# A four-layer graph network on one core: 35 gathers a group in place of 36, another decoding of the search keys, and another order of steps in layer 0

## What was changed

A group's slots become 33 and 2 packed ones: the third level of neighbours is served in six blocks, not seven, and 52 rows of it go to a packed slot (12 spills in place of 11). The blocks stand in another order (`ORDER`), and the part below `CUT` is two blocks (7 slots) where it was three (8 slots). Decoding takes the powers of two from the bits of the float key itself, and for groups 0 and 3 it is done in two halves of four tiles. The table of layer 0 is written behind the eighth tile of the matrix, where it was behind the seventh. The last group of layer 0 gathers into the matrix's own buffers. After the last tile the steps stand in another order: half of the turn back of group 1 (`back_a1`) before the last group's sort and the other behind it, `score2` and `weigh2` earlier, and the sum over lone rows of group 3 (`lone_c3`) behind `weigh3`.

```diff
-SERVED = [8, 8, 7, 5, 3, 2, 1]
+SERVED = [8, 8, 6, 5, 3, 2, 1]
...
-SPILL = [(7, 88, 0, 0), (8, 40, 0, 88),
-         (9, 20, 1, 0), (10, 8, 1, 20), (11, 6, 1, 28), (12, 4, 1, 34), (13, 4, 1, 38), (14, 4, 1, 42), (15, 4, 1, 46),
-         (4, 48, 1, 50), (6, 24, 1, 98)]
+SPILL = [(7, 76, 0, 0), (8, 38, 1, 0),
+         (9, 20, 1, 38), (10, 8, 1, 58), (11, 4, 1, 66), (12, 4, 1, 70), (13, 2, 1, 74), (14, 2, 1, 76), (15, 2, 1, 78),
+         (2, 52, 0, 76), (4, 34, 1, 80), (6, 14, 1, 114)]
...
+ORDER = [0, 5, 1, 2, 3, 4, 6, 7]
+DEPTH = [sum(n > GT - 1 - ORDER[c] for n in SERVED) for c in range(GT)]
...
-RUNS = [(7, 8), (6, 7), (5, 6), (3, 5), (1, 3), (0, 1)]
+RUNS = [(7, 8), (6, 7), (4, 6), (3, 4), (2, 3), (1, 2), (0, 1)]
...
-CUT = 3
-FIRST = 5
+CUT = 2
+FIRST = 4
...
-DVE_AFTER = {7: ["decode0", "classes0"], 8: ["rank0"], 9: ["index0", "lone_a0"], 10: ["turn0"], 11: ["lone_b0"], 12: ["pack0"], 14: ["lone_d0"],
+DVE_AFTER = {3: ["half_decode0"], 7: ["rest_decode0", "classes0"], 8: ["rank0"], 9: ["index0", "lone_a0"], 10: ["turn0"], 11: ["lone_b0"], 12: ["pack0"], 14: ["lone_d0"],
...
-             27: ["weigh1"], 28: ["pack2", "split1"], 29: ["splitb1"], 30: ["lone_d2"],
-             31: ["decode3", "classes3", "rank3", "index3", "lone_a3", "norm1", "turn2", "lone_b3", "score2", "weigh2", "pack3", "turn3",
-                  "lone_d3", "split2", "splitb2", "score3", "weigh3", "norm2", "split3", "splitb3",
+             27: ["weigh1"], 28: ["pack2", "half_decode3", "split1"], 29: ["splitb1"], 30: ["lone_d2"],
+             31: ["rest_decode3", "classes3", "rank3", "index3", "lone_a3", "score2", "pack3", "weigh2", "turn2", "split2", "splitb2", "norm1",
+                  "lone_b3", "turn3", "score3", "weigh3", "norm2", "split3", "splitb3", "lone_d3",
                   "late_score3", "late_weigh3", "late_split3", "late_splitb3", "norm3"]}
...
-            31: ["back1", "places3", "permute3", "lone_a3", "packs3", "score2", "weigh2", "lone_c3", "back2", "score3", "weigh3", "back3",
-                 "late_weigh3", "late_back3"]}
+            31: ["back_a1", "places3", "permute3", "packs3", "back_b1", "score2", "weigh2", "lone_a3", "back_a2", "back_b2", "score3", "weigh3",
+                 "lone_c3", "late_weigh3", "back_a3", "back_b3", "late_back3"]}
...
-             31: ["split1", "norm1", "lone_b3", "score2", "split2", "score3", "norm2", "split3", "late_score3", "late_split3", "norm3"]}
+             31: ["split1", "score2", "split2", "norm1", "lone_b3", "score3", "norm2", "split3", "late_score3", "late_split3", "norm3"]}
...
-                if t == 6:
+                if t == GT - 1:
                     sp.wait_ge(scores_made, 1)
...
-                if g >= 2:
-                    pool.wait_ge(returned, (g - 1) * HALVES)
+                if g == 2:
+                    pool.wait_ge(returned, HALVES)
...
+            def decode(g, lo, hi):
+
+                ts = slice(lo, hi)
+                keys, power, rest_of = found[:, ts, :], f_bits[:, ts, :], f_rest[:, ts, :]
+                dve.wait_ge(searched, g * GT + hi)
+                do(V.tensor_copy(column[:, ts, :], keys))
+                do(V.tensor_single_scalar(exponent[:, ts, :], keys.bitcast(I32), 23, op=ALU.logical_shift_right)); after()
+                do(V.tensor_single_scalar(column[:, ts, :], column[:, ts, :], (1 << KEY_SHIFT) - 1, op=ALU.bitwise_and))
+                do(V.tensor_single_scalar(power, exponent[:, ts, :], 23, op=ALU.logical_shift_left)); after()
+                do(V.tensor_tensor(rest_of, keys, power.bitcast(F32), ALU.subtract))
+                do(V.scalar_tensor_tensor(edge[:, ts, 0, :], exponent[:, ts, :], float(FOLDED), column[:, ts, :], ALU.mult, ALU.add)); after()
+                do(V.tensor_single_scalar(exponent[:, ts, :], f_rest_i[:, ts, :], 23, op=ALU.logical_shift_right)); after()
+                do(V.scalar_tensor_tensor(edge[:, ts, 1, :], exponent[:, ts, :], float(FOLDED), column[:, ts, :], ALU.mult, ALU.add)); after()
```

More of the change, by code:

```diff
@@ L35 @@
 LANES = GT * P
-SERVED = [8, 8, 7, 5, 3, 2, 1]
+SERVED = [8, 8, 6, 5, 3, 2, 1]
 DIRECT = len(SERVED)
-SPILL = [(7, 88, 0, 0), (8, 40, 0, 88),
-         (9, 20, 1, 0), (10, 8, 1, 20), (11, 6, 1, 28), (12, 4, 1, 34), (13, 4, 1, 38), (14, 4, 1, 42), (15, 4, 1, 46),
-         (4, 48, 1, 50), (6, 24, 1, 98)]
+SPILL = [(7, 76, 0, 0), (8, 38, 1, 0),
+         (9, 20, 1, 38), (10, 8, 1, 58), (11, 4, 1, 66), (12, 4, 1, 70), (13, 2, 1, 74), (14, 2, 1, 76), (15, 2, 1, 78),
+         (2, 52, 0, 76), (4, 34, 1, 80), (6, 14, 1, 114)]
 NSPILL = len(SPILL)
 NPACK = 2
-DEPTH = [sum(n > GT - 1 - c for n in SERVED) for c in range(GT)]
-RUNS = [(7, 8), (6, 7), (5, 6), (3, 5), (1, 3), (0, 1)]
+ORDER = [0, 5, 1, 2, 3, 4, 6, 7]
+DEPTH = [sum(n > GT - 1 - ORDER[c] for n in SERVED) for c in range(GT)]
+RUNS = [(7, 8), (6, 7), (4, 6), (3, 4), (2, 3), (1, 2), (0, 1)]
 assert all(len({DEPTH[c] for c in range(lo, hi)}) == 1 for lo, hi in RUNS)
-CUT = 3
-FIRST = 5
+CUT = 2
+FIRST = 4
 FIRST_SLOT = {}
@@ L73, in spill_chunk @@
 def spill_chunk(k):
-    return GT - 1 - served(k)
+    return ORDER.index(GT - 1 - served(k))
 def capacity(k):
@@ L134, in steps_after @@
         yield step[:-1], int(step[-1])
-AT = {0: 0, 5: 1, 6: 2, 7: 3, 1: 4, 2: 5, 3: 6, 4: 7}
-SPANS = {(0, GT): [(0, 4), (4, 8)], (CUT, GT): [(1, 4), (6, 8)], (0, CUT): [(0, 1), (4, 6)]}
+AT = {4: 0, 5: 1, 6: 2, 7: 3, 0: 4, 1: 5, 2: 6, 3: 7}
+SPANS = {(0, GT): [(0, 4), (4, 8)], (CUT, GT): [(0, 4), (6, 8)], (0, CUT): [(4, 6)]}
 PARTS = 3
@@ L195, in gat @@
         def gat(layer, g, width):
-            if layer == 0 or g < 2:
+            if layer == 0 and g < G - 1 or g < 2:
                 region = big[:, (g % 2) * GS * W0:(g % 2) * GS * W0 + GS * width]
             else:
-                region = work[:, (g - 2) * GS * W0:(g - 2) * GS * W0 + GS * width]
+                at = 0 if layer == 0 else (g - 2) * GS * W0
+                region = work[:, at:at + GS * width]
             return region.rearrange("p (s f) -> p s f", f=width)
@@ L250, in gnn_kernel @@
         pos_i = sb("pos_i", [P, 2, GT], I32)
+        moved = sb("moved", [P, 3, GT], F32)
         index = sb("index", [P, G, GT, DIRECT], I32)
@@ L332, in gnn_kernel @@
         ps_wa = banks[6][:, F:F + 2]
-        OWN_AT = {3: 0, 4: 1, 5: 2, 6: 3, 7: 4, 0: 5, 1: 6, 2: 7}
+        OWN_AT = {2: 0, 3: 1, 4: 2, 5: 3, 6: 4, 7: 5, 0: 6, 1: 7}
         def ps_own(c, n=1):
@@ L882, in permute @@
                     for t in range(GT):
-                        last = mm(ps_perm[:, c, :], sel[:, t, c * P:(c + 1) * P], data[:, g * GT + t, :], start=(t == 0), stop=(t == GT - 1))
+                        last = mm(ps_perm[:, c, :], sel[:, t, ORDER[c] * P:(ORDER[c] + 1) * P], data[:, g * GT + t, :], start=(t == 0), stop=(t == GT - 1))
                 last.then_inc(permuted, 1)
@@ L937, in add_runs @@
                         rows = got[:, FIRST_SLOT[first]:FIRST_SLOT[first] + n * depth, 0:F].rearrange("p (c k) f -> p c k f", c=n)
-                        opens = (first, end) in (runs(lo, hi)[0], (3, 5)) if lo else whole is None
+                        opens = (first, end) in (runs(lo, hi)[0], (3, 4)) if lo else whole is None and first == 1
                         late = layer > 0 and hi_all < GT
-                        if late:
-                            opens = first == 1
-                        closes = lo == 0 and (first == 0 and layer > 0 or first == 1 and not late)
+                        closes = first == 0 and layer > 0
                         for k in range(depth):
@@ L954, in sums @@
                             last = mm(ps_total(c), to_row[:, i, :], got[:, PACK_SLOT + SPILL[i][2], 0:F], start=False,
-                                      stop=(lo > 0 and c in (SPILLED[0], SPILLED[1]) and i == spilled[-1]))
+                                      stop=((c == SPILLED[1] or lo > 0 and c == SPILLED[0]) and i == spilled[-1]))
                     whole = lo == 0
@@ L962, in sums, with turn_back @@
                 last.then_inc(totals_ready, 1)
-            def turn_back(b):
+            def turn_back(b, halves):
                 _, g, lo, hi = BATCHES[b]
@@ L969, in turn_back @@
                 pe.wait_ge(split_made, b + 1)
-                for j in range(HALVES):
+                for j in halves:
                     if g and hi == GT:
@@ L1014, in _ @@
                         sums(G, W0)
-                    elif step == "back":
-                        turn_back(g)
+                    elif step in ("back_a", "back_b"):
+                        turn_back(g, [step == "back_b"])
                     elif step == "late_back":
-                        turn_back(G)
+                        turn_back(G, range(HALVES))
             pe.wait_ge(flag_made, 1)
@@ L1038, in _ @@
                         for t in range(GT):
-                            last = mm(ps_own(c)[:, 0, :], sel32[:, t, c * P:(c + 1) * P], ranked[:, g * GT + t, 0:F], start=(t == 0), stop=(t == GT - 1))
```

(32 more changed lines are left out.)

## The computation

```python
x = _layernorm(x + _L0_gnn_ref(adj, x, L0_gnn_attn), axis=-1)     # softmax over neighbours of leaky_relu(s_i + s_j), times x
x = _layernorm(x + _L1_gnn_ref(x, adj), axis=-1)                  # maximum over the neighbours' rows, 0 without neighbours
x = _layernorm(x + _L2_gnn_ref(x, adj), axis=-1)                  # the same
x = _layernorm(x + _L3_gnn_ref(x, adj, L3_gnn_W, L3_gnn_a), axis=-1)  # h = x @ W, softmax over neighbours, times h
```

## Where the time went without the edit

| what | before |
|---|---|
| median of 3 runs | 975.54 us (974.81 to 977.52) |
| the profiled execution's own time | 973.68 us |
| its span in the trace | 972.0 us |
| GpSimd busy | 581.8 us, 60% |
| VectorE busy | 496.4 us, 51% |
| TensorE busy (matmul) | 456.5 us, 47% |
| ScalarE busy | 245.4 us, 25% |
| share of GpSimd in the chain that ended last | 38% |
| share of TensorE in that chain | 22% |
| share of "issue" in that chain | 16% |

### Profiler output for the unedited kernel

One profiled execution on the slowest core, in us unless ns is written; L12 is line 12 of the kernel. 1 busy time (PEld: TensorE's weight loads), 2 busy tenths in 40 slices (PEclk: granted clock), 3 DMA queues, 4 the chain that ended last, 5 costly groups with the idle time before them and its releaser, 6 DMA issues.

```text
span 972.0 us, 10391 instructions
## 1 busy us (share of the span) xinstructions
PE 456.5 (47%) x3676; PEld 388.8 (40%) x3688; DVE 496.4 (51%) x1645; ACT 245.4 (25%) x374; POOL 581.8 (60%) x662
## 2 busy tenths in 40 slices
PE   1546759839458556234526003221215005093857
PEld 0213428628447556234526002221215005093757
DVE  5449485894881633566675506153443013558171
ACT  5757555652110320001010101020202005142220
POOL 4203777377275007777777477777773777777750
PEclk9777969969669887657667655555555657596967
DMA  9999998952122002233232222222211222223220
GB/s 361 423 420 422 389 382 325 325 176 54 25 59 42 23 23 48 65 63 65 63 77 53 54 54 65 62 67 60 76 51 44 54 54 53 55 64 66 53 60 25
DMA packets 36983, 119.02 MB, mean 122 GB/s; under 512 B 10680, under 2 KB 22720, under 8 KB 32576
## 3 DMA queue, kind: packets, MB, share of 16 engines
q1 hardware_dynamic: 17664, 79.29, 20.7%
q0 software_dynamic: 18688, 38.83, 18.1%
q10 hardware_dynamic: 576, 0.20, 0.1%
HBM read 107.67 MB, written 10.60 MB: 122 GB/s over the span
## 4 chain that ended last, share of the span: by engine, by line
POOL 38%; PE 22%; issue 16%; DVE 14%; DMA 8%; ACT 2%; SPq 0%; ACTq 0%; DVEq 0%; POOLq 0%
POOL big L638 25%; POOL work L638 14%; PE bank L944 6%; DMA work<-in_adj_dram 5%; PE bank L977 4%; PE bank L1078 4%; PE bank L1007 2%; PE bank L861 2%; PE bank L954 2%; DMA big<-table,index 1%; DVE big L1335 1%; DVE sel_mem L1335 1%; DVE sel_mem L1253 1%; DVE moments L1466 1%; DVE sel_mem L1327 1%
## 5 line engine op out<-in xcount | busy, mean ns | idle before, releaser
L638 POOL DMA_INDIRECT big<-table,index x348 | 340.8, 979 | 210.6 <-issue 104.5
L638 POOL DMA_INDIRECT work<-table,index x212 | 200.5, 946 | 64.6 <-issue 64.6
L725 ACT ACTIVATE work<-work 128x4096 bf16<-128x4096 uint32 x32 | 115.6, 3614 | 66.9 <-PE bank L861 38.9
L1039 PE MATMUL bank<-ranked,sel_mem 128*128 128x128 f32 x512 | 66.6, 299 | 94.5 <-DVE sel_mem L1520 94.5
L710 ACT ACTIVATE deviation<-variance 128x5 f32<-128x5 f32 (+2 forms) x32 | 6.5, 204 | 401.5 <-DVE variance L1471 401.5
L1039 PEld LDWEIGHTS bank<-ranked,sel_mem 128*128 128x128 f32 x512 | 65.8, 214 | 95.5 <-DVE sel_mem L1520 95.5
L861 PE MATMUL bank<-work,fold_w 128*128 128x512 bf16 x244 | 72.9, 450 | 1.3 <-issue 0.9
L944 PE MATMUL bank<-big,shifts 128*128 128x128 f32 (+1 forms) x324 | 56.3, 337 | 19.1 <-ACT big L798 10.6
L920 PE MATMUL bank<-dst_parts,shifts_bf 128*128 128x3 bf16 x88 | 3.6, 167 | 129.5 <-DVE dst_parts L1166 129.5
L1530 DVE TENSOR_REDUCE big<-big 128x128 f32<-128x896 f32 (+5 forms) x24 | 31.2, 1299 | 60.5 <-DMA big<-table,index 60.1
L944 PEld LDWEIGHTS bank<-big,shifts 128*128 128x128 f32 x324 | 50.7, 223 | 21.4 <-issue 19.4
(11 more groups left out here) (242 smaller groups left out, 960.9 us busy)
## 6 DMA issues: line engine op xcount, KB each, us to landing
work<-in_adj_dram SPq DMA_DIRECT2D x32, 2048.0 KB, 11.9
big<-table,index POOLq DMA_INDIRECT x348, 2.5
work<-table,index POOLq DMA_INDIRECT x212, 2.6
table<-record SPq DMA_DIRECT2D x1, 2112.0 KB, 16.3
table<-ranked SPq DMA_DIRECT2D x8, 258.0 KB, 4.2
sel_mem<-in_x_dram SPq DMA_DIRECT2D x1, 2048.0 KB, 9.3
out_dram<-ranked SPq DMA_DIRECT2D x6, 256.0 KB, 2.7
table<-work SPq DMA_DIRECT2D x4, 325.0 KB, 2.4
```

Source lines behind the costliest of these rows:

```text
L638: pool.indirect_dma_start(out=got[:, slot, :], out_offset=None, in_=table, in_offset=bass.IndirectOffsetOnAxis(ap=ap, axis=0)).then_inc(la ...
L725: nc.scalar.activation(mask_buf[t % 2], adj_buf[t % 3].bitcast(U32), ACT.Copy, accum_out=row_sum[:, t:t + 1]).then_inc(masked, 1)
L1039: last = mm(ps_own(c)[:, 0, :], sel32[:, t, c * P:(c + 1) * P], ranked[:, g * GT + t, 0:F], start=(t == 0), stop=(t == GT - 1))
```

## On the chip

Faster: a run takes 2.5% less time than it did.

The changed kernel takes 950.72 us (950.15 to 951.33, 4 runs) against 975.17 us before (971.98 to 977.52, 4 runs): a ratio of 0.9754, 95% interval 0.9725 to 0.9783, or 24 us less. The profiled execution took 950.15 us, with a span of 948.1 us. The times of one kernel differ by some 3 us from chip to chip, so experiments are compared by their ratio to the kernel before on the same chip.

A forecast was written before the change was run, and what follows sets the result against it. GpSimd's successive gathers were taken to bound layers 1 and 2, VectorE and TensorE most of layer 3, with decoding and waits in layer 0. Gains of 10 + 2 + 5 + 10 + 4 = 31 us gave 944 us, range 932 to 956.

The forecast's parts named there:

- Order of steps: Layer 0 behind the last tile: group 2's scores and sums start sooner, lone sum fills a later TensorE gap; 10 of 18.7 us.
- Decoding: Layer 0 behind the last tile: decoding on the path falls from 9.4 to about 4.5 us, a gain of 5 us.
- Front of the tile loop: Wait for group 0's gathers, 9.1 us in its last piece: earlier eighth tile, half decode, one gather fewer give some 4 us.
- Layers 1 and 2: GpSimd's gathers, 1.24 us a slot: one slot fewer in four groups gives 5 us a layer, reductions behind nearly as long.
- Layer 3: Only gathers of groups 0 and 1 lie on the chain: 2.5 us, of which 2 left for six blocks above the cut.
- The slower end, a table that lands too late,: Layer 0's table lands 16 us too late, delaying group 0's gathers, new order gaining nothing: 980 us; chance of slower 0.04.

## Afterwards

### Why the prediction was right, and where it missed

The forecast was 944 us, from a sum of 31 us, in a range of 932 to 956; the kernel takes 950.72 us, 24 us less than before. Direction and range hold. In the traces 31 - 23.9 = 7.1 us are missing: 3.6 belong to the order of steps in layer 0, 1.8 to layers 1 and 2, 1.25 to layer 3 and 0.4 to the decoding and the front.

The main cause of the gain is the new order of steps behind the last tile, in layer 0. With the old order put back alone the kernel took 961.85 us, a ratio of 0.9894 to the kernel before where the whole change has 0.9754: 13.6 us of the 24, give or take 3.3; in the traces layer 1 then starts 10.2 us later. Within the order it is mostly the sum over lone rows, a step of 7.2 us on TensorE: with the old order but this one step moved behind group 3's sums, layer 1 starts 7.1 to 7.6 us earlier again. The old decoding put back alone costs 5.6 us, give or take 3.2, and the 35 slots alone give 4.6 us (ratio 0.9953, interval 0.9935 to 0.9972). The first two were taken out of the change and the third put into the kernel before; together they make 23.8 us of the 24.

Point by point:

- **Order of steps, forecast 10 us out of 18.7 us: the lone sum's 7.3 us and VectorE's wait of 11.4 us ahead of group 3's scores.** The lone sum was the right place to look. The wait was counted too high. Before the change TensorE ended it, by turning back group 2:

```profile
303.89 12.17 PE L977 MATMUL bank<-big,sel_mem 128*128 128x128 bf16 x192 [4.67 <-issue]
```

  In the changed kernel TensorE still takes 12.6 us for this, and VectorE fills that time with steps that used to stand ahead of group 2's scores, among them group 1's norms. It works on them from 284.42 to 298.5 us, so in the end group 3's scores wait for VectorE, by 0.71 us:

```profile
285.25 12.56 PE L980 MATMUL bank<-big,sel_mem 128*128 128x128 bf16 x192 [5.46 <-DVE ranked L1494]
298.52 0.45 PE L925 MATMUL bank<-dst_parts,shifts_bf 128*128 128x3 bf16 x12 [0.71 <-DVE dst_parts L1169]
```

  So the wait fell from 11.38 to 0.19 us, but this stretch did not get shorter by it. What was gained is that group 2's weighing comes sooner: its sums start at 265.65 where they started at 279.52, of which group 3's earlier sort gives 8.6 us and the place of the scores ahead of the norms 5.25. Little of that lasts: with the old order and only the lone sum moved, VectorE still waited 8.23 us ahead of group 3's scores, and layer 1 started only 2.5 to 3.1 us later than with the whole new order.

  At group 3's sums the gain beyond the decoding is 8.5 us, and 2.1 us of it are lost by the start of layer 1, because the lone sum and the late sums now stand ahead of group 3's turn back; the forecast had allowed for such a loss. So the two traces leave 105.87 - 99.51 = 6.4 us between group 3's first gather and layer 1's.

  One part of the missing 3.6 us shows in the trace: the second half of group 1's turn back lies on the chain with 8.19 us, and group 2's scores wait 7.10 us for it. Its products ran at a granted clock of 0.64, while the first half took 5.52 us at 1.00. No run moved it, so what it is worth stays open. Undoing the order costs more than 6.4 us, since TensorE then turns back all of group 1 ahead of group 3's sort and takes 2.65 us of the decoding's gain, and the slots lengthen this stretch by some 0.9 us, which the forecast left out. The 10 us were a share taken of two numbers of which one was no price, so that they came near the measured size is partly luck.
- **Decoding, forecast 5 us.** Right: 9.38 us became 4.46 us, a gain of 4.9 us, and the old decoding alone costs 5.6 us by the times.
- **Front of the tile loop, forecast 4 us for an earlier eighth tile, the half decode and one gather fewer.** Right in size, 3.9 us at the first gather and 3.7 us at the last tile, but the parts don't add. TensorE folds each tile into search keys, and the sort of group 0 stands behind the tenth tile's fold in its list, at 72.5 us. Either the late table write or the short decoding is enough to reach that point: the first gather came at 82.6 us with the write moved and the old decoding, at 82.7 us with the reverse, and at 85.8 us with neither.
- **Layers 1 and 2, forecast 10 us from 1.24 us a slot.** They gave 5.15 and 3.02 us. In layer 1 the forecast held, but with it the reductions there now end together with the gathers: VectorE begins the last blocks without a wait, where it waited 1.06 us for the last gather. In layer 2 the step that failed is that the reductions behind a layer's last gather stay nearly as long. The way from the last gather to the next layer's first grew from 15.77 to 17.19 us: six blocks stand above the cut now, and ScalarE takes its work in the order of its list, so the low blocks' square root, with its input ready at 715.70, ran at 720.39, behind a copy for the upper blocks. With that square root moved ahead the way is 15.47 us. The Trainium skill, page "Perfetto Trace Analysis", section "Tensor Engine Instruction (MATMUL, LD_WEIGHTS)", says that ScalarE's execution queue is strictly first in, first out. This trace agrees, with 4.69 us between input and start. The other half microsecond is in the gathers themselves, 174.46 us from first to last where four slots fewer should have left 173.9.
- **Layer 3, forecast 2 us.** The gathers of groups 0 and 1 gave the 2.5 us: from the first gather to group 1's landing 92.05 us became 89.55. Behind that, 130.3 us became 132.05, a loss of 1.75 us where half a microsecond was set aside; sums and norms with six upper blocks took 0.9 us more in group 1 and 0.4 in group 2, and the wait ahead of the last 128 products grew from 3.80 to 4.75 us. The layer gave 0.75 us.
- **The slower end, a table that lands too late,** did not come: with the old decoding the first gather came at 82.6 us with the late write and at 85.8 us with the early one.

### What to carry to other kernels

Where engines take hand-made lists of steps, work that nothing waits for yet should stand in the list where that engine would idle, not ahead of a step that others wait for: one such sum of 7.2 us was worth about 7 us here. The length of a wait is not its price: look at what the engine that ends it is doing, for if that work takes as long as before, filling the wait gains only what the moved steps gave up at their old place. Here 8.2 us of a wait of 11.4 could stay at a cost of 2.5 to 3.1 us. Two parts that both end in the same later wait count once. When a bottleneck's work shrinks, look at what is right behind it: with fewer gathers, a square root in ScalarE's list took back over a microsecond of layer 2's gain, and in layer 1 the reductions end with the gathers, so a further slot off would gain little there (an inference; no run took one).

### What the runs showed of the hardware

The moved sum did more than fill a gap: it kept TensorE's clock up. With the old order TensorE was idle for 6.29 us ahead of group 3's turn back; the granted clock of the products that followed was 0.82 and 144 of them took 9.84 us, 68 ns each. With the sum moved into that gap it was 1.00, the level of 2.4 GHz, and they took 8.15 us, 57 ns each. So 1.7 of the 7.1 to 7.6 us that the move gave come from the clock. With the slots alone the gap of 6.29 us is there as well, and the same products took 9.89 us at 0.82. In the changed kernel 96 such products of group 1's turn back, with TensorE idle for 4.75 and 1.75 us shortly before, ran at 0.64 and took 8.33 us with a few small ones among them; the other 96 of that turn back, right behind a fold, took 5.52 us at 1.00. The Trainium skill, page "TensorE: Matmul & The Clock Gate", section "Wait — 56ns, not 53.3ns?", gives 55.6 ns from start to start for 128 columns at 2.4 GHz and 106.7 ns at 1.2 GHz. The measured 57 ns agree with the first, and the 68 ns lie between the two.
